# ScalarE evicts the high part of the attention terms ahead of the result, in a fused two-layer graph attention kernel

## The chip, the cores and the metric

The kernel runs on one core of one Trainium2 chip. The metric is the device time of one execution in microseconds (us); lower is better. The core has a matrix engine (TensorE, PE in the rows), a vector engine (VectorE, DVE), an activation engine (ScalarE, ACT), a general engine (GpSimd, POOL) and a queue engine that issues the DMAs (SyncE, SP). Each engine runs its own stream of instructions in order; they meet through semaphores.

## The reference, cut to what matters

Two attention layers over 128 graphs of 64 nodes with 384 features, each followed by a residual and a layer norm. The change lies in the second layer, whose logits are sums of one term by row and one by column:

```python
x = _layernorm(x + _L0_gnn_ref(x, ..., adj))            # 6 heads, softmax, Wf
# second layer, 12 heads of 32
h = jnp.einsum('bnd,ade->bane', feat_in, W)
th = jnp.tanh(h)
attn_src = jnp.einsum('bane,aeo->bano', th, w_src)      # the terms
attn_dst = jnp.einsum('bane,aeo->bano', th, w_dst)
attn = attn_src + jnp.swapaxes(attn_dst, 2, 3)          # the logits
attn = jnp.where(attn >= 0, attn, 0.2 * attn)
attn = jax.nn.softmax(jnp.where(~adj[:, None], -999.0, attn), axis=-1)
feat_out = jax.nn.elu(jnp.einsum('banm,bame->bane', attn, h) + b)
gate = jax.nn.sigmoid(feat_in @ H_w.T + H_b)
x = _layernorm(x + gate * feat_out + (1.0 - gate) * feat_in)   # the result
```

## The kernel before, in words

The 8192 tokens go in 32 chunks of 256 (four graphs), and five chunks are in flight: in step T the first layer's scores are made for chunk T, its output for chunk T - 1, the second layer's projection, terms and gate for chunk T - 2, its logits, softmax and product with the values for T - 3, and the last layer norm and the output for T - 4. Every engine has its own hand-written order of one step (the functions `step` of L332 on SP, L463 on POOL, L617 on ACT, L814 on VectorE and L904 on PE), and `steps` (L249) runs it: T = 0 to 5 as straight code, T = 6 to 29 as a loop of 12 passes with two steps each (where the values of the waits are computed in registers), T = 30 to 36 as straight code. Nothing but semaphores orders one engine against another; a function `wait` names the semaphore and the count.

Products of fp32 operands are made from a high and a low half of each operand, in three matmuls (L877 to L879). So an operand that comes out of PSUM is evicted twice: ACT copies it as the high part, VectorE subtracts that copy for the low part.

The work around the change, in one step:

- PE: ... the projection with wf (first layer), then for chunk T - 2 six small matmuls with `w_terms` that give the terms in bank 0 (L1003); 24 transposes of the probabilities of chunk T - 3 (L893); three gate products with `hw`, into banks 1, 0 and 1. The second one waits for `s_terms_lo`, since the terms lie in bank 0 (L1016); the third waits for the first `gate_out`, since both use bank 1 (L1018). Then the product of probabilities and values (L1030), and the next step.
- ACT: ... `exp0`, `tanh` twice, `result` twice (L604, it waits for POOL's `s_shift2`), `terms_high` (L562, it waits for the terms of L1003), `probs1_out` four times (L586, for the transposes), `gate_out` three times (L568, for the gate products). The next step begins with `below_zero` (L592), which waits for L1030, and the exponential behind it (L598).
- VectorE: ... `first_probs1` (L774), the residual, `terms_low` (L735, it waits for `terms_high`), sums and statistics of the first layer.
- POOL: ... `sub0` (L409), then from the statistics of the last layer norm the inverse deviation (L453) and `shift` (L461), which `result` uses.
- SP: the output's DMA (after both halves of `result`), and behind it in the queue `exchange`: it waits for both parts of the terms, writes them to `terms_scratch` in HBM (L322) and reads them back as rows (`sum_right`, `sum_left`), from which PE makes the logits in the next step (L927). ACT's `slope` (L575) and VectorE's `leaky` (L747) work on these logits.

Of the kernel before, what the change touches and what calls it, by code (L numbers as in the profile page):

```python
# [6 lines left out]
def graph_attention_pair(nc, x_tok, x_feat, adj_heads, adj_nodes, wq, bq, wk, bk, wv, bv, wf, bf,  # L7
# [48 lines left out]
    with ctx:  # L56
# [147 lines left out]
        def rows_of(g):  # L204
            return pair[1][:, :, g * KT * N:(g + 1) * KT * N].rearrange("p h (f n) -> p h f n", n=N)

        def six(b):

            return b[:, 0:KT * P].rearrange("p (s n) -> p s n", n=N)

        def tokens_of(t, b):

            return t[:, :, :].rearrange("p f (g b n) -> p (f g) b n", b=2, n=N)[:, :, b, :]
# [4 lines left out]
        def wait(eng, s, T, on, k, per, n):  # L218

            if on(k):  # L220
                eng.wait_ge(s, upto(T, k, per, n))
# [22 lines left out]
        def wait_dma(eng, sems, T, par, on, k, times=1):  # L244

            for s, v in dma_count(sems, T, par, on, k, times):
                eng.wait_ge(s, v)
# [232 lines left out]
        def _(act):  # L480
# [10 lines left out]
            def x_high(T, par, on, k=-1):  # L491

                if on(k):
                    i = (par + k) % 2
                    wait_dma(act, s_x_in, T, par, on, k)
                    wait(act, s_v, T, on, k + 2, 2, 2)
                    act.activation(xh[i][:, :, :], xt[i][:, :, :], ACT.Copy).then_inc(s_xh, 1)

            def q_out(T, par, on, m):
                if on(0):  # L500
                    wait(act, s_qk, T, on, 0, 3, m + 1)
                    wait(act, s_s0, T, on, 1, 1, 1)
                    act.activation(qT[:, m, :], bank[1 - m % 2][:, 0:C], ACT.Identity, bias=bq_col[:, m:m + 1]).then_inc(s_qk_sb, 1)  # L503

            def k_out(T, par, on, m):
                if on(0):
                    wait(act, s_qk, T, on, 0, 3, m + 1)
                    wait(act, s_s0, T, on, 1, 1, 1)
                    act.activation(kT[:, m, :], bank[1 - m % 2][:, C:2 * C], ACT.Identity, bias=bk_col[:, m:m + 1]).then_inc(s_qk_sb, 1)

            def v_out(T, par, on, g):
                if on(0):
                    wait(act, s_v, T, on, 0, 2, g + 1)
                    wait(act, s_pv0, T, on, 2, 1, 1)
                    act.activation(v[par][:, g, :], bank[g][:, 0:D], ACT.Copy).then_inc(s_v_sb, 1)

            def exp0(T, par, on):
                if on(0):
                    wait(act, s_sub0, T, on, 0, 1, 1)
                    act.activation(s0_all(par), s0_all(par), ACT.Exp).then_inc(s_exp0, 1)  # L520

            def probs0_out(T, par, on, g):
                if on(1):
                    wait(act, s_t0, T, on, 1, 1, 1)
                    wait(act, s_pv0, T, on, 2, 1, 1)
                    act.activation(p0T[:, g, :, :, :].rearrange("p h j n -> p (h j) n"), six(bank[6 + g]), ACT.Copy).then_inc(s_t0_sb, 1)

            def ctx_high(T, par, on, g):
                if on(1):
                    wait(act, s_pv0, T, on, 1, 1, 1)  # L530
                    wait(act, s_wf, T, on, 2, 2, g + 1)
                    act.activation(tokens_of(ch, g), six(bank[6 + g]), ACT.Copy).then_inc(s_ch, 1)

            def x1_high(T, par, on, g):
                if on(2):
                    wait(act, s_x1t, T, on, 2, 1, 1)
                    wait(act, s_gate, T, on, 3, 3, 3)
                    act.activation(tokens_of(x1h, g), six(bank[2 + g]), ACT.Copy).then_inc(s_x1h, 1)

            def x1_out(T, par, on, g):  # L540
                if on(2):
                    wait(act, s_x1t, T, on, 2, 1, 1)
                    wait(act, s_z, T, on, 4, 1, 1)
                    act.activation(tokens_of(x1T[par], g), six(bank[2 + g]), ACT.Copy).then_inc(s_x1t_sb, 1)
# [7 lines left out]
            def tanh(T, par, on, g):  # L552
                if on(2):
                    wait(act, s_ht, T, on, 2, 1, 1)
                    wait(act, s_terms, T, on, 3, 1, 1)
                    act.activation(tokens_of(thT, g), six(bank[6 + g]), ACT.Tanh).then_inc(s_th, 1)

            def terms_high(T, par, on):
                if on(2):
                    wait(act, s_terms, T, on, 2, 1, 1)  # L560
                    wait(act, s_scratch, T, on, 3, 16 * KT, 16 * KT)
                    act.activation(terms[0:96, 0, :], bank[0][0:96, 0:C], ACT.Copy).then_inc(s_terms_hi, 1)  # L562
# [8 lines left out]
            def slope(T, par, on, part):  # L571
                if on(3):
                    wait(act, s_logit, T, on, 3, 2, part + 1)
                    wait(act, s_t1, T, on, 4, 2, 2)
                    act.activation(a1_half(part), logits(part), ACT.Copy, scale=ALPHA).then_inc(s_slope, 1)  # L575

            def exp1(T, par, on, part):
                if on(3):
                    wait(act, s_sub1, T, on, 3, 2, part + 1)
                    act.activation(a1_part(part), a1_part(part), ACT.Exp).then_inc(s_exp1, 1)  # L580
# [7 lines left out]
            def below_zero(T, par, on, g):  # L588
                if on(4):
                    wait(act, s_pv1, T, on, 4, 1, 1)  # L590
                    wait(act, s_u1, T, on, 5, 2, 2)
                    act.activation(tokens_of(el, g), six(bank[2 + g]), ACT.Relu,  # L592
                                   bias=b1_neg[:, :], scale=-1.0).then_inc(s_neg, 1)

            def exp_below(T, par, on):
                if on(4):
                    wait(act, s_neg, T, on, 4, 2, 2)
                    act.activation(el[:, :, :], el[:, :, :], ACT.Exp, scale=-1.0).then_inc(s_el, 1)  # L598

            def result(T, par, on, g):  # L600
                if on(4):
                    wait(act, s_shift2, T, on, 4, 1, 1)
                    wait_dma(act, s_out, T, par, on, 6)
                    act.activation(res[par][:, g, :].rearrange("p (f h n) -> p h f n", h=2, n=N), rows_of(g), ACT.Identity,  # L604
                                   bias=shift[:, g:g + 1], scale=rstd[1][:, g:g + 1]).then_inc(s_res, 1)

            def weights_high(T, par, on):
                if on(0) and not on(1):
                    for n in range(3, len(ORDER)):
                        high_half(n)  # L610
# [6 lines left out]
            def step(T, par, on):  # L617
                below_zero(T, par, on, 0)
                below_zero(T, par, on, 1)
                exp_below(T, par, on)  # L620
                q_out(T, par, on, 0)
                k_out(T, par, on, 0)
                slope(T, par, on, 0)
                slope(T, par, on, 1)
                x_high(T, par, on)
                q_out(T, par, on, 1)
                k_out(T, par, on, 1)
                q_out(T, par, on, 2)
                k_out(T, par, on, 2)
                weights_high(T, par, on)  # L630
                x1_high(T, par, on, 0)
                x1_high(T, par, on, 1)
                probs0_out(T, par, on, 0)
                x1_out(T, par, on, 0)
                x1_out(T, par, on, 1)
                v_out(T, par, on, 0)
                exp1(T, par, on, 0)
                probs0_out(T, par, on, 1)
                v_out(T, par, on, 1)
                ctx_high(T, par, on, 0)  # L640
                ctx_high(T, par, on, 1)
                exp1(T, par, on, 1)
                h_out(T, par, on, 0)
                h_out(T, par, on, 1)
                exp0(T, par, on)
                tanh(T, par, on, 0)
                tanh(T, par, on, 1)
                result(T, par, on, 0)
                result(T, par, on, 1)
                terms_high(T, par, on)  # L650
                probs1_out(T, par, on, 0, 0)
                probs1_out(T, par, on, 0, 1)
                probs1_out(T, par, on, 1, 0)
                probs1_out(T, par, on, 1, 1)
                gate_out(T, par, on, 0)
                gate_out(T, par, on, 1)
                gate_out(T, par, on, 2)
# [408 lines left out]
```

## Time and profile before

| | |
|---|---|
| three runs | 988.06, 985.0, 986.91 us; median 986.91 |
| profiled execution | 987.06 us, of which the span from first to last instruction is 984.5 |
| granted TensorE clock | 0.965 of full speed on average |
| PE busy | 892.7 us, 91% of the span |
| VectorE busy | 727.2 us, 74% |
| ScalarE busy | 619.7 us, 63% |
| GpSimd busy | 521.8 us, 53% |
| DMA | 47.40 MB, mean 48 GB/s |

Busy shares are means over the whole execution. The two views that are used below are the list of waits (who stood still, for whom, how often) and the timeline (one instruction or a merged group per row, with the idle time ahead of it and what ended it in brackets). In the timeline a step is recognised by its six matmuls of L1003.

### The profile page before, as it was taken

What the parts mean: (1) busy time and instruction counts of PE and PEld (TensorE: products, weight loads), DVE (VectorE), ACT (ScalarE), POOL (GpSimd) and SP (SyncE); (2) the same over time, 40 slices, a digit from 0 to 9 for tenths busy, and PEclk for the clock granted to TensorE, in tenths of its full rate; (3) what the DMA queues carried; (4) which work ended last, traced back from release to release, by engine and by line L of the source; (5) the groups of instructions that cost most, each with busy time, mean ns of one, the idle gap of its engine ahead of it and who ended that gap; (6) DMA issues with size and microseconds to landing.
All of it is one profiled execution on the core that took longest, in us unless ns stands there. A gap on an engine that the chain in (4) does not pass through costs nothing.

```text
span 984.5 us, 33474 instructions
## 1 busy us (share of the span) xinstructions
PE 892.7 (91%) x13094; PEld 809.3 (82%) x13094; DVE 727.2 (74%) x1229; ACT 619.7 (63%) x1256; POOL 521.8 (53%) x467
## 2 busy tenths in 40 slices
PE   4899999999999999999999999999999999996541
PEld 4788999888899898989898898888989898995531
DVE  2446787777888777778888787788878777886653
ACT  4345777666676776666667676666667666674442
POOL 4335655556556555565665555655655556544221
PEclk9999999999999999999999999999999999997675
DMA  7201121111111111111111111111111110100000
GB/s 206 82 22 38 40 58 57 56 56 37 36 39 51 55 55 55 55 37 37 35 55 55 55 55 55 37 36 36 55 55 55 55 55 21 39 22 4 23 21 33
DMA packets 51614, 47.40 MB, mean 48 GB/s; under 512 B 18800, under 2 KB 51440, under 8 KB 51568
## 3 DMA queue, kind: packets, MB, share of 16 engines
q1 hardware_dynamic: 51568, 46.76, 16.4%
q8 instruction: 32, 0.52, 0.2%
q14 instruction: 14, 0.11, 0.0%
HBM read 32.58 MB, written 14.16 MB: 47 GB/s over the span
## 4 chain that ended last, share of the span: by engine, by line
PE 47%; issue 21%; POOL 20%; DVE 5%; ACT 5%; DMA 0%; ACTq 0%; POOLq 0%; SPq 0%; DVEq 0%
PE pair L877 13%; PE pair L879 11%; PE pair L878 11%; POOL a L441 5%; PE pair L893 3%; POOL xl L403 3%; POOL xb L422 3%; POOL s L409 2%; POOL rstd L453 2%; PE pair L1030 2%; ACT p1T L586 2%; POOL a L446 2%; PE pair L958 2%; PE pair L927 1%; PE pair L971 1%
## 5 line engine op out<-in xcount | busy, mean ns | idle before, releaser
L441 POOL TENSOR_TENSOR a<-a,st 128x768 f32<-128x768 f32 x64 | 114.6, 1790 | 201.6 <-DVE st L759 201.6
L877 PE MATMUL pair<-xh,wq_hi 128*128 128x256 f32 x288 | 88.0, 305 | 20.4 <-POOL xl L403 13.0
L604 ACT ACTIVATE res<-pair,shift,rstd 128x384 f32<-128x384 f32 x64 | 39.6, 669 | 97.4 <-POOL shift L461 97.4
L781 DVE SCALAR_TENSOR_TENSOR u<-el,b_neg,pair 128x384 f32<-128x384 f32 x64 | 36.4, 612 | 83.2 <-ACT el L598 83.2
L877 PE MATMUL pair<-x1h,hw_hi 128*128 128x256 f32 x288 | 87.4, 304 | 10.0 <-DVE terms L735 7.7
L503 ACT ACTIVATE qT<-pair,bq_col 128x256 f32<-128x256 f32 x96 | 45.7, 476 | 72.5 <-PE pair L879 72.4
L879 PE MATMUL pair<-xh,wq_lo 128*128 128x256 f32 x288 | 81.1, 281 | 0.0
L877 PEld LDWEIGHTS pair<-xh,wq_hi 128*128 128x128 f32 x288 | 54.8, 190 | 32.0 <-issue 30.5
L878 PE MATMUL pair<-xl,wq_hi 128*128 128x256 f32 x288 | 81.0, 281 | 0.0
L877 PE MATMUL pair<-xh,wk_hi 128*128 128x256 f32 x288 | 81.0, 281 | 0.0
L878 PE MATMUL pair<-xl,wk_hi 128*128 128x256 f32 x288 | 80.7, 280 | 0.0
L879 PE MATMUL pair<-xh,wk_lo 128*128 128x256 f32 x288 | 80.7, 280 | 0.0
L878 PE MATMUL pair<-x1l,hw_hi 128*128 128x256 f32 x288 | 80.0, 278 | 0.0
L879 PE MATMUL pair<-x1h,hw_lo 128*128 128x256 f32 x288 | 79.9, 277 | 0.0
L877 PE MATMUL pair<-w_hi,x1h 128*128 128x384 f32 x192 | 70.1, 365 | 8.1 <-POOL x1l L436 8.1
L428 POOL TENSOR_TENSOR ve<-mv,eps_first 128x2 f32<-128x2 f32 x32 | 6.3, 197 | 128.8 <-DVE mv L723 128.8
L877 PE MATMUL pair<-wf_hi,ch 128*128 128x384 f32 x192 | 69.1, 360 | 2.6 <-issue 2.6
L877 PEld LDWEIGHTS pair<-x1h,hw_hi 128*128 128x128 f32 x288 | 54.0, 187 | 20.3 <-DVE terms L735 10.5
L764 DVE TENSOR_REDUCE st<-a 128x12 f32<-128x768 f32 x64 | 60.6, 947 | 13.0 <-ACT a L580 12.9
L753 DVE COPY_PREDICATED_SCALAR a<-no_edge,masked_val 128x768 f32 x64 | 70.0, 1093 | 0.1
L414 POOL TENSOR_TENSOR s<-s,st 128x768 f32<-128x768 f32 x32 | 56.5, 1765 | 24.8 <-DVE st L700 24.8
L446 POOL TENSOR_TENSOR a<-a,st 128x768 f32<-128x768 f32 x32 | 47.2, 1475 | 41.0 <-DVE st L769 40.9
(128 smaller groups left out, 3142.5 us busy)
## 6 DMA issues: line engine op xcount, KB each, us to landing
xt<-x_feat SPq DMA_DIRECT2D x32, 384.0 KB, 3.4
xtok<-x_tok SPq DMA_DIRECT2D x32, 384.0 KB, 3.2
out<-res SPq DMA_DIRECT2D x32, 384.0 KB, 2.5
terms_scratch<-terms SPq DMA_DIRECT2D x96, 16.0 KB
adj<-adj_heads SPq DMA_DIRECT2D x32, 32.0 KB, 3.1
adj<-adj_nodes SPq DMA_DIRECT2D x64, 16.0 KB, 2.7
sum_left<-terms_scratch SPq DMA_DIRECT2D x64, 12.0 KB
sum_right<-terms_scratch SPq DMA_DIRECT2D x32, 24.0 KB
```

What stands on the lines that cost most here:

```text
L403: pool.tensor_tensor(xl[i][:, :, :], xt[i][:, :, :], xh[i][:, :, :].bitcast(F32), ALU.subtract).then_inc(s_xl, 1)
L414: pool.tensor_tensor(s0_all(par), s0_all(par), stat0(par, 2), ALU.mult).then_inc(s_p0, 1)
L441: pool.tensor_tensor(a1_part(part), a1_part(part), stat1(0, part), ALU.subtract).then_inc(s_sub1, 1)
L446: pool.tensor_tensor(a1_part(1), a1_part(1), stat1(2, 1), ALU.mult).then_inc(s_p1b, 1)
L503: act.activation(qT[:, m, :], bank[1 - m % 2][:, 0:C], ACT.Identity, bias=bq_col[:, m:m + 1]).then_inc(s_qk_sb, 1)
L604: act.activation(res[par][:, g, :].rearrange("p (f h n) -> p h f n", h=2, n=N), rows_of(g), ACT.Identity, bias=shift[:, g:g + 1], scale=rs ...
L753: dve.copy_predicated(a1[:, j, :], no_edge[:, :].unsqueeze(1).broadcast_to([P, J1 // 2, C]), masked_val[:, :].unsqueeze(2).broadcast_to([P ...
L764: dve.tensor_reduce(stat1_out(1, part), a1_part(part), AX.X, ALU.add).then_inc(s_sum1, 1)
L781: dve.scalar_tensor_tensor(tokens_of(u, g), tokens_of(el, g), b1_neg1[:, :], six(bank[2 + g]), ALU.add, ALU.max).then_inc(s_u1, 1)
L877: pe.matmul(out_ap, lh, rh, start=(k == 0), stop=False)
L878: pe.matmul(out_ap, lh, rl, start=False, stop=False)
L879: mm = pe.matmul(out_ap, ll, rh, start=False, stop=(k == KT - 1))
```

## The change

In ACT's step the call of `terms_high` goes from behind the two calls of `result` to ahead of them. No function changes, no instruction is added or left out, and every wait keeps its semaphore and its count; the other engines' orders stay.

```diff
@@ -645,9 +645,9 @@
                 exp0(T, par, on)
                 tanh(T, par, on, 0)
                 tanh(T, par, on, 1)
+                terms_high(T, par, on)
                 result(T, par, on, 0)
                 result(T, par, on, 1)
-                terms_high(T, par, on)
                 probs1_out(T, par, on, 0, 0)
                 probs1_out(T, par, on, 0, 1)
                 probs1_out(T, par, on, 1, 0)
```

## Rows read from the trace of the kernel before

**Rows 1.** List of waits, PE, whole span; us in total, times, longest us.

```profile
PE pair L877 <- DVE terms L735: 7.7, 14, 1.1
...
PE pair L927 <- DMA sum_left<-terms_scratch: 5.1, 4, 2.7
```

**Rows 2.** Whole span: ACT's waits for L1003, and what `terms_low` waited for.

```profile
ACT terms L562 <- PE pair L1003: 7.9, 7, 3.1
...
  ACT terms L562: 33.5, 25
```

**Rows 3.** Timeline, step T = 18; start us, us, engine, line, operation, idle before.

```profile
517.45 0.63 PE L1003 MATMUL pair<-thT,w_terms 128*32 128x256 f32 x6
517.87 1.23 ACT L604 ACTIVATE res<-pair,shift,rstd 128x384 f32<-128x384 f32 x2 [2.71 <-POOL shift L461]
519.00 0.37 ACT L562 ACTIVATE terms<-pair 96x256 fp32r<-96x256 f32 x1
519.26 1.62 ACT L586 ACTIVATE p1T<-pair 128x384 f32<-128x384 f32 x4
520.75 1.00 ACT L568 ACTIVATE gate<-pair,hb_half 128x256 f32<-128x256 f32 x2
521.29 0.19 PEld L877 LDWEIGHTS pair<-x1h,hw_hi 128*128 128x128 f32 x1 [0.26 <-ACT gate L568]
522.53 1.17 PE L1030 MATMUL pair<-p1T,h 64*32 64x64 f32 x96
```

**Rows 4.** Timeline, step T = 19 (the loop's second half).

```profile
544.97 0.63 PE L1003 MATMUL pair<-thT,w_terms 128*32 128x256 f32 x6
545.92 0.20 POOL L461 TENSOR_TENSOR shift<-zero,ve 128x2 f32<-128x2 f32 x1
546.23 1.24 ACT L604 ACTIVATE res<-pair,shift,rstd 128x384 f32<-128x384 f32 x2 [3.49 <-POOL shift L461]
547.62 1.62 ACT L586 ACTIVATE p1T<-pair 128x384 f32<-128x384 f32 x4
547.76 0.42 DVE L735 TENSOR_TENSOR terms<-pair,terms 96x256 fp32r<-96x256 f32 x1 [1.66 <-ACT terms L562]
548.24 0.39 PE L877 MATMUL pair<-x1h,hw_hi 128*128 128x256 f32 x1 [0.51 <-DVE terms L735]
550.88 1.17 PE L1030 MATMUL pair<-p1T,h 64*32 64x64 f32 x96
```

**Rows 5.** Timeline, step T = 4, straight code ahead of the loop.

```profile
123.12 0.20 POOL L461 TENSOR_TENSOR shift<-zero,ve 128x2 f32<-128x2 f32 x1
123.35 1.24 ACT L604 ACTIVATE res<-pair,shift,rstd 128x384 f32<-128x384 f32 x2 [1.31 <-POOL shift L461]
124.21 0.63 PE L1003 MATMUL pair<-thT,w_terms 128*32 128x256 f32 x6
124.90 0.38 ACT L562 ACTIVATE terms<-pair 96x256 fp32r<-96x256 f32 x1 [0.31 <-PE pair L1003]
...
128.94 1.17 PE L1030 MATMUL pair<-p1T,h 64*32 64x64 f32 x96
```

**Rows 6.** Timeline, step T = 32, straight code behind the loop, and the next logits.

```profile
911.71 0.41 SPq L349 DMA_DIRECT2D out<-res  x1
912.12 0.38 ACT L562 ACTIVATE terms<-pair 96x256 fp32r<-96x256 f32 x1 [0.44 <-PE pair L1003]
913.02 2.03 SPq L322 DMA_DIRECT2D terms_scratch<-terms  x3
...
921.97 0.95 DVE L747 TENSOR_TENSOR a<-a,pair 128x768 f32<-128x768 f32 x1 [0.44 <-ACT a L575]
```

**Rows 7.** Timeline, POOL and VectorE: `sub0` and `edge_bias`, T = 19 and T = 30.

```profile
539.61 1.49 POOL L409 TENSOR_TENSOR s<-s,st 128x768 f32<-128x768 f32 x1
539.72 1.53 DVE L675 TENSOR_SCALAR bias_m<-adj 128x256 f32<-128x256 uint8 x1
...
849.43 0.28 DVE L675 TENSOR_SCALAR bias_m<-adj 128x256 f32<-128x256 uint8 x1
```

## The prediction

> **What bounds the kernel now.** I read the page first (TensorE, PE, is busy 91% of the span, ScalarE, ACT, 63%), then the waits of PE and ACT, then the timeline of single steps, since the change only matters around one point of a step. A step here is one pass T of the hand-written order, on 256 tokens. I measure inside it from t, the start of the first of the six matmuls that make the terms (L1003). From there PE has fixed work: the terms, the 24 transposes of the second attention's probabilities, three gate products and then the matmuls of L1030, whose start I call pv1. Where PE waits for nothing, pv1 comes 4.73 us after t (128.94 - 124.21) [rows 5].
>
> The list of waits says what is not covered: PE stands 14 times, 7.7 us together, before the second gate product, which may start only when VectorE has taken the low part of the terms [rows 1]. VectorE waits for the high part in 25 steps, and ACT itself waits for the terms in 7 [rows 2]. So there are three kinds of step, told apart by when POOL's `shift` for the result ends:
>
> - Early shift: the 7 steps in which ACT waits for PE's terms, all unrolled ones. In T = 2 and 3 there is no result yet; T = 4, 5, 30, 31 and 32 are left. `shift` ends 0.89 us before t, the result is done at 124.59 and the terms start at 124.90; PE waits for nothing [rows 5].
> - Near shift: 11 steps (25 - 14), the even ones of the loop from T = 8 on. `shift` releases the result 0.42 after t, the terms are evicted behind it at 1.55, although their matmuls began at 0. pv1 is at 5.08 (522.53 - 517.45) [rows 3].
> - Late shift: 14 steps, 13 of the loop and T = 33. `shift` ends 1.15 after t. ACT waits 3.49 us for it with the terms long there. PE waits 0.51 us for the low part, and pv1 is at 5.91 (550.88 - 544.97) [rows 4].
>
> The second wait of PE is easily overlooked: the third gate product writes the bank of the first, so it waits for ACT's first `gate_out`. In the near step it was released by that and nothing else (0.26 us) [rows 3]. `gate_out` stands in ACT's order behind result, terms and the four evictions of L586. **So what ACT does up to L586 sets pv1, in all loop steps: 1.49 us from L586 to `gate_out` (520.75 - 519.26), 1.78 from there to pv1 (522.53 - 520.75)** [rows 3].
>
> **The change, part by part.** Nothing is added or removed: 32 evictions of 0.37 us pass 2 x 0.56 us of result. ACT's instructions run in order, so a step in which the terms are late now holds the result up, and one in which the shift is late no longer holds the terms up.
>
> *Near-shift steps.* In front of the result now stands the wait for the terms. Outside the loop ACT starts them 0.69 after t (124.90 - 124.21) [rows 5]. In the loop the same engine needs longer from a release: 0.11 from the end of `shift` to the result (546.12 to 546.23) [rows 4] against 0.03 outside (123.32 to 123.35) [rows 5]. I add the 0.08: 0.77. The terms then hold the engine for 0.26 (519.00 to 519.26), the two results for 1.13 (517.87 to 519.00) [rows 3]. L586 starts at 0.77 + 0.26 + 1.13 = 2.16 instead of 1.81, and pv1 moves with it: +0.35. Bounds: +0.27 without the 0.08, +0.45 with it twice. 11 x 0.35 = +3.85 us (2.97 to 4.95). Here the low part of the terms is had sooner, and that is worth nothing, since PE did not wait for it.
>
> *Late-shift steps.* The terms slip into the 3.49 us of idle time, the result starts at 1.26 as before, L586 follows it at 2.39 instead of 2.65 [rows 4]. PE's wait of 0.51 for the low part is gone, but the next wait is right behind it: `gate_out` starts at 2.39 + 1.49 = 3.88, pv1 comes at 5.66 instead of 5.91. The gain is the eviction's own 0.26, not the wait: -0.26 x 13 = -3.38 us (-0.20 to -0.30 each: -2.6 to -3.9).
>
> *Early-shift steps.* The result, until now done while the terms are still being made, moves behind them: 0.69 + 0.26 + 1.13 puts L586 at 2.08, `gate_out` at 3.57 and pv1 at 5.35 instead of 4.73: +0.62. Before, PE covered all of ACT's work here; this cover is gone. Four such steps (T = 4, 5, 30, 31): +2.48 us (2.0 to 3.0, with 0.5 and 0.75 each). The fifth, T = 32, has the SP queue behind it as well. SP sends the result's output ahead of the terms' exchange through HBM. There the output went out at 911.71 and the exchange at 913.02, when the low part was ready; PE's longest wait for the rows that it brings, 2.7 us, comes right after [rows 1], then ACT's slope waits for the logits, and VectorE 0.44 for that [rows 6]. With the terms at 912.12 as before the result ends near 913.6, its DMA takes 0.41 to issue, and the exchange starts near 914.2. That step costs +1.2 (0.62 if it is covered, 1.3 at most).
>
> *T = 33* is of the late kind: -0.26. In the loop the exchange is pushed back too (in near steps some 0.4, of which 0.35 goes along with pv1); none of the four waits of PE for these rows [rows 1] lies in the loop, so I take it as covered, at nothing, and the bound is a rival below.
>
> *What does not move.* `shift` is the end of a chain that starts anew in each step with the previous pv1 (eviction, exponential, then VectorE and POOL almost without a gap). Nothing in it depends on the terms of its own step, so its distance to pv1 stays and the kinds of step stay as they are. VectorE's later work (sums, statistics, reciprocal) comes earlier, in late steps by up to the 1.66 us that it now waits for the terms [rows 4], and ends in idle time.
>
> Sum: 3.85 - 3.38 + 2.48 + 1.2 - 0.26 = +3.9 us (1.4 to 6.4) against the profiled execution's own 987.06 us, of which 984.5 are the span. The median of the three runs is 986.91, so I expect 990.8 (988.3 to 993.3).
>
> **One rule weighed.** In late steps POOL starts the subtraction of L409 at 539.61, VectorE the mask of L675 at 539.72, and that mask takes 1.53 us; where VectorE came first it took 0.28 [rows 7]. The Trainium skill (SBUF — State Buffer, "Who interferes with whom") says that VectorE, in its modes that use two ports, and GpSimd share a port pair that whoever issues first holds for its whole instruction. The trace agrees with 1.53 against 0.28. By this rule a change that moves one of the two by over 0.11 us would move `shift`; that is the second rival.
>
> **The rivals.**
> - *Faster: the wait for the low part is the whole bound of the late steps.* Then all 7.7 us of it go [rows 1], and what is lost outside the loop (3.7) and in near steps (3.85) stays or is partly covered; without the latter 987.06 - 7.7 + 3.7 - 0.26 = 982.8. For it speaks that this is the one wait on the list that the change takes away. It decides by whether `gate_out` ends before the third product's turn, in an unhindered step at 3.5 (4.73 [rows 5] less that product's 1.24, 521.29 to 522.53 [rows 3]). Against it: `gate_out` starts at 3.88 even after the change. 9%.
> - *No change: the order of L409 and L675 flips in late steps.* `shift` would end 1.25 us sooner there, behind it the terms are the bound: L586 at 2.16 against 2.65, -0.49 x 13 = -6.4 instead of -3.4, in sum +0.9, 987.8 by the median. For it: a margin of 0.11 us [rows 7]. Against it: both hang on the previous pv1. 10%.
> - *Slower still: the exchange is not covered in the loop.* SP now has it behind a later output DMA; if the logits wait for it by 0.2 us in each of the 24 loop steps, +4.8: 995.6. Against it: no such wait in the loop now [rows 1]. 9%.
>
> **How the numbers follow.** My forecast has 72%. A measurement of this kernel can tell about 0.3%, 3.0 us, from no change; the forecast's 3.9 lies close to that, so of its 72 I give 54 to slower by more than that and 18 to within it. With the rivals: slower 0.63, within 0.28 (18 + 10), faster 0.09. The range takes the forecast's own bounds and the flipped order: 987.0 to 993.5; outside are the fast rival and the late exchange.
>
> **What would show it.** In near steps L586 starts 2.1 to 2.2 us after t and ACT waits for L1003, in 11 more steps than now. In late steps the wait of PE for the low part is gone, and one for `gate_out` of about 0.8 us stands before the third gate product. pv1 is 5.4 after t in near steps, 5.66 in late and 5.35 in early ones. The prediction is wrong if pv1 in late steps falls below 5.5, if the shift moves against the previous pv1, or if PE waits for the rows inside the loop.

## The result, and the profile after

The changed kernel takes 990.38 us, median of 7 runs (986.9 to 991.22), beside 985.0 us for the kernel before (7 runs, 984.53 to 988.06): ratio 1.0042, 95% interval 1.0025 to 1.0059. By the ratio it is slower by 4.1 us (2.5 to 5.8), clear of no change by little; the medians lie 5.4 us apart. The forecast was +3.9 us. The profiled execution has a span of 988.3 us against 984.5, at the same granted clock of 0.965.

What PE waited for has changed its name. The list of waits of PE in the changed kernel (us in total, times, longest) no longer has VectorE's low part of the terms, which stood there with 7.7 us [rows 1]; it has ACT's `gate_out`, with more:

```profile
PE pair L877 <- ACT gate L568: 16.9, 31, 1.4
...
PE pair L927 <- DMA sum_left<-terms_scratch: 7.3, 4, 3.0
```

The two sums, -7.7 and +16.9, are not the price of the change: part of the wait for `gate_out` stood in the kernel before too, under the weight loads (the section on the prediction shows that row). All four waits for the rows of the exchange lie outside the loop, one ahead of it and three behind it, as before.

And ACT now waits for the terms in all 32 steps, where it waited in 7 [rows 2]:

```profile
ACT terms L562 <- PE pair L1003: 94.6, 32, 3.1
```

The timeline of the same near-shift step, T = 18, answers to [rows 3]: the terms start 0.77 after t (518.61), the result behind them although `shift` had ended at 518.93, L586 at 2.16 and L1030 at 5.45:

```profile
518.61 0.63 PE L1003 MATMUL pair<-thT,w_terms 128*32 128x256 f32 x6
518.73 0.20 POOL L461 TENSOR_TENSOR shift<-zero,ve 128x2 f32<-128x2 f32 x1
519.38 0.38 ACT L562 ACTIVATE terms<-pair 96x256 fp32r<-96x256 f32 x1 [3.06 <-PE pair L1003]
519.66 1.22 ACT L604 ACTIVATE res<-pair,shift,rstd 128x384 f32<-128x384 f32 x2
520.77 1.62 ACT L586 ACTIVATE p1T<-pair 128x384 f32<-128x384 f32 x4
522.26 0.85 ACT L568 ACTIVATE gate<-pair,hb_half 128x256 f32<-128x256 f32 x2
522.80 0.39 PE L877 MATMUL pair<-x1h,hw_hi 128*128 128x256 f32 x1 [0.41 <-ACT gate L568]
524.06 1.17 PE L1030 MATMUL pair<-p1T,h 64*32 64x64 f32 x96
```

In the late-shift step T = 19, which answers to [rows 4], the low part of the terms is made at 1.19 after t instead of 2.79, and PE does not wait for it. It waits instead at the next product, 0.66 us, for `gate_out`; L1030 comes at 5.68 instead of 5.91:

```profile
546.49 0.63 PE L1003 MATMUL pair<-thT,w_terms 128*32 128x256 f32 x6
547.26 0.38 ACT L562 ACTIVATE terms<-pair 96x256 fp32r<-96x256 f32 x1 [3.00 <-PE pair L1003]
547.68 0.42 DVE L735 TENSOR_TENSOR terms<-pair,terms 96x256 fp32r<-96x256 f32 x1
547.75 1.24 ACT L604 ACTIVATE res<-pair,shift,rstd 128x384 f32<-128x384 f32 x2
548.88 1.63 ACT L586 ACTIVATE p1T<-pair 128x384 f32<-128x384 f32 x4
550.93 0.38 PE L877 MATMUL pair<-x1h,hw_hi 128*128 128x256 f32 x1 [0.66 <-ACT gate L568]
552.17 1.17 PE L1030 MATMUL pair<-p1T,h 64*32 64x64 f32 x96
```

And the straight step T = 4, which answers to [rows 5], where PE had waited for nothing:

```profile
124.09 0.63 PE L1003 MATMUL pair<-thT,w_terms 128*32 128x256 f32 x6
124.78 0.38 ACT L562 ACTIVATE terms<-pair 96x256 fp32r<-96x256 f32 x1 [2.86 <-PE pair L1003]
126.17 1.61 ACT L586 ACTIVATE p1T<-pair 128x384 f32<-128x384 f32 x4
128.20 0.39 PE L877 MATMUL pair<-x1h,hw_hi 128*128 128x256 f32 x1 [0.33 <-ACT gate L568]
129.44 1.17 PE L1030 MATMUL pair<-p1T,h 64*32 64x64 f32 x96
```

Step by step, pv1 measured from t in the two profiled executions (the distance from the first L1003 to the first L1030 of a step; within a row the steps differ by at most 0.05, and the last column adds up all of them):

| steps | how many | before | foretold | after | change x count |
|---|---|---|---|---|---|
| near shift (T = 8, 10, ... 28) | 11 | 5.08 | 5.43 | 5.45 | +4.0 |
| late shift (T = 6, 7, 9, ... 29) | 13 | 5.91 | 5.66 | 5.68 | -3.1 |
| T = 4, 5, 31, 32 | 4 | 4.73 | 5.35 | 5.35 | +2.5 |
| T = 30 | 1 | 4.73 | 5.35 | 5.49 | +0.8 |
| T = 33 | 1 | 6.60 | 6.34 | 6.48 | -0.1 |

The sum is +4.1 us; the spans differ by 3.8, the rest lies in the start of the execution (t of T = 3 at 97.08 before, at 96.95 after) and in the distances from pv1 to the next t.

### The profile page after: what moved, and what is told of

It is laid out like the page before. It is cut to its first block, busy times and chain, and to the rows that moved or that the text cites. A ratio compares the mean times of both kernels' runs of the same rounds, so it can differ in the third digit from the quotient of the medians.

```text
span 988.3 us, 33474 instructions
## 1 busy us (share of the span) xinstructions
PE 890.2 (90%) x13094; PEld 808.6 (82%) x13094; DVE 728.5 (74%) x1229; ACT 616.8 (62%) x1256; POOL 522.5 (53%) x467
## 4 chain that ended last, share of the span: by engine, by line
PE 48%; issue 21%; POOL 19%; ACT 5%; DVE 5%; DMA 0%; ACTq 0%; POOLq 0%; SPq 0%; DVEq 0%
PE pair L877 14%; PE pair L879 11%; PE pair L878 11%; POOL a L441 5%; PE pair L893 3%; POOL xl L403 2%; POOL xb L422 2%; ACT p1T L586 2%; PE pair L1030 2%; POOL rstd L453 2%; POOL s L409 2%; PE pair L958 2%; POOL a L446 2%; PE pair L927 2%; PE pair L971 2%
## 5 line engine op out<-in xcount | busy, mean ns | idle before, releaser
L562 ACT ACTIVATE terms<-pair 96x256 fp32r<-96x256 f32 x32 | 12.2, 380 | 94.6 <-PE pair L1003 94.6
L877 PE MATMUL pair<-wv_hi,xh 128*128 128x384 f32 x192 | 67.7, 352 | 0.0
```

What stands on the lines that cost most here:

```text
L877: pe.matmul(out_ap, lh, rh, start=(k == 0), stop=False)
```

## The experiments

Every kernel below was timed beside the kernel before on the same chip; the ratios are against that. The first four ran together, and the last four.

**1. The edit in the late-shift steps only.**

```diff
+                late = T == 33 if isinstance(T, int) else par == 1
+                if late:
+                    terms_high(T, par, on)
                 result(T, par, on, 0)
                 result(T, par, on, 1)
-                terms_high(T, par, on)
+                if not (late):
+                    terms_high(T, par, on)
```

> The terms go ahead of the result only in the loop's odd steps and in T = 33, elsewhere the order of before. Main theory (pv1 is set by when ACT reaches the first gate_out; in a step where shift comes last, the moved eviction fills idle time): pv1 5.66 to 5.70 after t in the odd steps instead of 5.91, 12 x -0.25 and -0.1 in T = 33, in sum -3.2 us against before (ratio 0.9968). Rival 1 (VectorE's low part is the whole bound of the odd steps): pv1 falls to 5.3 or less there, -7 us or more (0.993). Rival 2 (terms first costs wherever it stands, through the output and exchange behind it in SP's queue): not faster than before.

Measured: 984.75 us, ratio 0.9972 (0.9955 to 0.9989). In the odd steps pv1 was 5.64 to 5.67 after t (5.91 before), and PE's wait had moved, as in T = 19 here (the file's lines are 4 further down from L650 on):

```profile
543.35 0.63 PE L1007 MATMUL pair<-thT,w_terms 128*32 128x256 f32 x6
547.77 0.38 PE L881 MATMUL pair<-x1h,hw_hi 128*128 128x256 f32 x1 [0.65 <-ACT gate L568]
549.01 1.17 PE L1034 MATMUL pair<-p1T,h 64*32 64x64 f32 x96
```

So the same edit is a gain where `shift` comes last, and the gain is about the eviction's own time (0.24 to 0.30 us per step) and not the 0.51 us and more that PE had waited for the low part: rival 1 falls. Rival 2 falls too, the kernel is faster. In the execution that was traced, T = 30, which has the order of before here, was 1.04 slower; the section on the prediction says by what.

**2. The edit in all other steps.** The condition of 1 is turned round (`if not late:` ahead of the result, `if late:` behind it).

> The opposite half: the terms go ahead of the result everywhere but in the loop's odd steps and T = 33. Main theory: +0.36 in the 11 near-shift steps, +0.6 to 0.8 in the five straight ones T = 4, 5, 30, 31, 32, -0.27 in T = 6, in sum +7.0 us against before (1.007), and this and late_only together give the +3.8 of the whole change. Rival (the cost lies in the straight steps at the end alone): +3.5 us (1.0035).

Measured: 991.9 us, ratio 1.0048 (1.0029 to 1.0067). The forecast 1.007 lies just above the interval and the rival's 1.0035 inside it, so the time alone speaks for the rival. The trace decides against it: 7 near-shift steps rose by 0.33 to 0.37 each and the straight ones by 0.63 to 0.77, so the cost was not in the straight steps alone. Four of the eleven (T = 14, 16, 24, 26) fell into the late-shift kind (the last section shows how), and rose by 0.59 each. What took time back lies behind the loop: t came 23.77 after the previous pv1 in T = 32 (24.71 before) and 21.63 in T = 33 (22.62), 1.9 us together. Such shifts in these two steps come and go from one traced kernel to the next, and their cause is not shown. Expected was also that the two halves add up to the whole. By the ratios they give +2.0 us (-2.8 and +4.7) beside +4.1, by the spans of the profiled executions +3.8 (-2.0 and +5.8) beside +3.8; the intervals are too wide to say more.

**3 and 4. The first `gate_out` ahead of two of the evictions**, in the kernel before and in the changed one. It attacks the second wait alone and leaves the place of the terms.

```diff
                 probs1_out(T, par, on, 0, 0)
                 probs1_out(T, par, on, 0, 1)
+                gate_out(T, par, on, 0)
                 probs1_out(T, par, on, 1, 0)
                 probs1_out(T, par, on, 1, 1)
-                gate_out(T, par, on, 0)
```

> Before, and ACT's first gate_out goes from behind the four evictions of the probabilities to behind the second of them. Main theory (the third gate product waits for that gate_out): near-shift steps lose their wait, pv1 4.75 instead of 5.08; in late-shift steps the wait for the low part of the terms stays and is now the last one, pv1 about 5.5 instead of 5.91. -3.9 - 5.2 - 0.4 = -9.5 us against before (0.990). Rival (the low part is the whole bound): near steps gain, late ones nothing: -3.9 us (0.996).

> The same move of gate_out in the changed kernel. Main theory: with that wait gone the price of the late result is covered again in near-shift and straight steps (pv1 4.75), and the sooner low part is worth something in late-shift steps (pv1 about 4.95): -3.9 - 12.5 - 0.9 + 0.5 = -16.8 us against before (0.983), some 7 us below gate_early_before, so that the same edit changes its sign. Rival (the cost of terms first lies in the output's DMA and the exchange behind the later result): it stays some 4 us above gate_early_before.

Measured: in the kernel before 976.89 us, ratio 0.9893 (0.9869 to 0.9918); in the changed one 970.19 us, 0.9828 (0.9805 to 0.9851). The intervals do not meet. With the order of before, a late-shift step (T = 19) has its wait for the low part of the terms still, now as the only one, and pv1 at 5.51:

```profile
539.67 0.63 PE L1003 MATMUL pair<-thT,w_terms 128*32 128x256 f32 x6
542.93 0.39 PE L877 MATMUL pair<-x1h,hw_hi 128*128 128x256 f32 x1 [0.50 <-DVE terms L735]
543.06 0.48 ACT L568 ACTIVATE gate<-pair,hb_half 128x256 f32<-128x256 f32 x1
545.18 1.17 PE L1030 MATMUL pair<-p1T,h 64*32 64x64 f32 x96
```

With the terms first the view names no wait in the gate products of the same step, and pv1 is at 4.91 (`gate_out` ends at 3.62, just behind the third product's turn at 3.5):

```profile
537.02 0.63 PE L1003 MATMUL pair<-thT,w_terms 128*32 128x256 f32 x6
538.20 0.42 DVE L735 TENSOR_TENSOR terms<-pair,terms 96x256 fp32r<-96x256 f32 x1
540.15 0.49 ACT L568 ACTIVATE gate<-pair,hb_half 128x256 f32<-128x256 f32 x1
541.93 1.17 PE L1030 MATMUL pair<-p1T,h 64*32 64x64 f32 x96
```

Near-shift steps and the straight ones up to T = 32 stand at 4.73 in both kernels, but for the few that changed their kind in these executions (T = 26 and 30 in the first, T = 24 and 28 in the second, where four late-shift steps went the other way, to 4.73). So the edit that costs 4 us as it was made is worth 6 to 7 us once the wait behind it is out of the way (6.7 by the medians, 6.2 by the spans). The price of the later result was `gate_out`, and not the output's DMA or the exchange behind it. The exchange is not far off, though: in this last kernel the list of PE's waits names the rows 10 times instead of 4, six of them in or next to the loop (0.2 to 0.8 us each):

```profile
PE pair L927 <- DMA sum_left<-terms_scratch: 10.8, 10, 2.9
```

**5 and 6. `edge_bias` forward on VectorE**, to a place where POOL is idle, in both kernels. It attacks the lateness of `shift`: in VectorE's order the mask of `edge_bias` (L675) stands ahead of the statistics that `shift` is made from, and there it is held up behind POOL's subtraction (L409) [rows 7].

```diff
                 gated(T, par, on)
+                edge_bias(T, par, on)
                 mask1(T, par, on, 0)
 ...
-                edge_bias(T, par, on)
                 sum1(T, par, on, 1)
```

> Before, and VectorE's edge_bias goes forward to behind its call of gated, where POOL stands idle. Main theory (in the loop shift is late because edge_bias, behind sub0 on POOL, waits for it, 1.3 to 1.5 us against 0.28): edge_bias takes 0.28, shift ends before t in all loop steps, which turn into early-shift steps: pv1 4.73 to 4.80. 11 x -0.35 + 13 x -1.18 = -19 us against before (0.981). Rival (the shift's chain is held by the statistics of the last layer norm, not by edge_bias): shift moves by less than 0.3 us, not faster than before by over 3 us.

> The same move of edge_bias in the changed kernel. Main theory: shift is early in all steps, and there the result waits for the terms: pv1 5.45 in the loop, 5.35 outside, so 11 x 0.37 - 13 x 0.46 + 3.2 - 0.1 = +1.2 us against before (1.001); the terms ahead of the result then cost about 20 us (2%) against mask_mid_before, five times what they cost in the kernel as it is. Rival (the price of the edit does not hang on when shift comes): it stays 4 us above mask_mid_before.

Measured: in the kernel before 969.13 us, ratio 0.9826 (0.9799 to 0.9853); in the changed one 988.64 us, 1.0026 (1.0012 to 1.0041). The edit costs 19.5 us here, 2.0%, by the medians of the same chip. The line of L675 in the kernel before (duration in ns: shortest, median, longest)

```profile
L675 DVE TENSOR_SCALAR bias_m<-adj x32: 282/1322/1529, 13.5 to 849.4; 128x256 f32<-128x256 uint8 x32
```

reads with `edge_bias` forward

```profile
L675 DVE TENSOR_SCALAR bias_m<-adj x32: 231/286/291, 13.6 to 823.3; 128x256 f32<-128x256 uint8 x32
```

With that, `shift` ends 0.9 us before t in every step of the loop (before: 0.31 after it in near-shift steps, 1.15 in late-shift ones). In the order of before T = 19 then runs as the straight steps do, the result ahead of the terms without holding anything up, pv1 at 4.73:

```profile
535.41 0.19 POOL L461 TENSOR_TENSOR shift<-zero,ve 128x2 f32<-128x2 f32 x1
535.72 1.23 ACT L604 ACTIVATE res<-pair,shift,rstd 128x384 f32<-128x384 f32 x2 [1.47 <-POOL shift L461]
536.50 0.63 PE L1003 MATMUL pair<-thT,w_terms 128*32 128x256 f32 x6
537.27 0.38 ACT L562 ACTIVATE terms<-pair 96x256 fp32r<-96x256 f32 x1 [0.33 <-PE pair L1003]
541.23 1.17 PE L1030 MATMUL pair<-p1T,h 64*32 64x64 f32 x96
```

With the terms first the result waits for them although `shift` is long there, and pv1 is at 5.45 in all 24 loop steps:

```profile
545.00 0.20 POOL L461 TENSOR_TENSOR shift<-zero,ve 128x2 f32<-128x2 f32 x1
546.13 0.63 PE L1003 MATMUL pair<-thT,w_terms 128*32 128x256 f32 x6
546.90 0.38 ACT L562 ACTIVATE terms<-pair 96x256 fp32r<-96x256 f32 x1 [3.06 <-PE pair L1003]
547.18 1.22 ACT L604 ACTIVATE res<-pair,shift,rstd 128x384 f32<-128x384 f32 x2
550.32 0.39 PE L877 MATMUL pair<-x1h,hw_hi 128*128 128x256 f32 x1 [0.41 <-ACT gate L568]
551.58 1.17 PE L1030 MATMUL pair<-p1T,h 64*32 64x64 f32 x96
```

The price of the edit thus hangs on when `shift` comes, and both rivals fall. The gain of 5 stayed 2 us under the forecast. pv1 fell by all that was foretold (the step differences add up to -19.3), but t came 0.14 to 0.27 later after the previous pv1 in the odd steps of the loop and in T = 4, 5, 6 and 30 (2.2 us over all steps, though T = 32 and 33 came 0.7 sooner each); why is not shown. Experiment 6 has the same shift, 2.0 us, and lies above its forecast of 1.001.

**7 and 8. Both moves**, in the kernel before and in the changed one.

> Before with both moves, edge_bias forward and the first gate_out behind the second eviction of the probabilities. Main theory: PE's order of one step without a wait is reached by mask_mid_before already, so only T = 33 gains 0.4: as mask_mid_before within 1 us (0.981). Rival (gate_out is still waited for somewhere in the loop): some us below it.

> The changed kernel with both moves. Main theory: the late result is covered (the probabilities' evictions start 2.1 to 2.2 after t, gate_out ends at 3.4, ahead of the third product's turn at 3.5), pv1 4.73: as mask_mid_gate_early_before within 1 us, so here the same edit is worth nothing. Rival (the exchange behind the later result delays the logits): some us above it.

Measured: 969.14 us, ratio 0.9816 (0.9784 to 0.9847), and 967.75 us, 0.9819 (0.9789 to 0.9848). The two cannot be told apart, nor from experiment 5, and pv1 is at 4.73 in every step of the loop in both. With `shift` early and `gate_out` early the place of the terms is worth nothing that can be measured. These two kernels are 1.8% faster than the kernel before; against experiment 6, the changed kernel with `edge_bias` alone moved, the second is 21 us faster.

## Why the prediction was right

*The place of the bound.* That what ACT does up to L586 sets pv1 held in all steps: in experiments 3 and 4, where only `gate_out` moved, the waits went as foretold, and in the changed kernel PE waits for it 31 times; besides the 0.26 us in [rows 3] two more rows of before point to it. The first is from the list of waits, under the weight loads and not under the matmuls: 25 times, once in each loop step and in T = 33. The second is from the late-shift step T = 19, where this wait comes 1.4 us behind that for the low part:

```profile
PEld pair L877 <- ACT gate L568: 7.1, 25, 0.3
549.65 0.19 PEld L877 LDWEIGHTS pair<-x1h,hw_hi 128*128 128x128 f32 x1 [0.30 <-ACT gate L568]
```

ACT's wait for the terms was foretold for 11 more steps; it stands in all of them, since in late-shift steps too ACT now reaches the terms ahead of `shift`. There it costs nothing.

*Near-shift steps.* Foretold +0.35 with L586 at 2.16; measured 2.16 and +0.37. The two terms that were put together from different rows both stand in the trace of after: the terms start at 0.77 in the loop, 0.69 outside, and hold the engine 0.28 (519.38 to 519.66).

*Late-shift steps.* Foretold -0.26 each, measured -0.23 to -0.28 (-3.1 instead of -3.4 over the 13), with PE's wait of 0.66 for `gate_out` in place of the 0.51 for the low part (foretold 0.8). This was the step on which the sign of the whole hung. Who reads only the list of waits sees 7.7 us that the edit takes away [rows 1] and forecasts a gain; those 7.7 us do go, but the next wait, which they had left at 0.30 in such a step, grows in their place.

*Straight steps.* +0.62 each as foretold. One term was too large: T = 32 was put at +1.2, for the exchange behind the later output, and cost 0.62. The exchange did start later (917.49, which is 2.74 after t, against 1.59), but its three writes were issued in 1.12 us instead of the 2.03 of [rows 6], which gave most of that back (why they were issued faster is not shown); VectorE's wait for the slope grew from 0.44 to 0.69 only, and t of T = 33 came 22.62 after pv1 in both. The other late output, ahead of T = 32, raised PE's wait for the rows there from 0.30 to 1.50, of which 0.14 reached t. So the third rival falls: in the loop PE did not wait for the rows, and behind it little came through. One was too small: T = 30 moved by 0.76, since there `shift` went from 0.89 before t to 1.06 after it.

*What does not move.* That the steps keep their kinds was right in the loop and wrong in T = 30. The cause is the pair of [rows 7], between whose two instructions no semaphore stands. In T = 30 of before VectorE's mask started at 849.43, 0.02 us ahead of POOL's subtraction. In the changed kernel POOL was first (the first row is from before, the others from after):

```profile
849.45 1.60 POOL L409 TENSOR_TENSOR s<-s,st 128x768 f32<-128x768 f32 x1
851.17 1.48 POOL L409 TENSOR_TENSOR s<-s,st 128x768 f32<-128x768 f32 x1
851.22 1.57 DVE L675 TENSOR_SCALAR bias_m<-adj 128x256 f32<-128x256 uint8 x1
```

The edit is not needed for it: in experiment 3, where the terms have the order of before in all steps, POOL was first in T = 30 too, and in experiment 1, where T = 30 has it. Whether the edit makes it likelier is not shown, as one execution of each kernel was traced. The share of the second rival that is true is thus the mechanism, at another place. By the rule of the Trainium skill that the prediction weighed (SBUF — State Buffer, "Who interferes with whom"), the first to issue holds the shared port pair. The trace agrees in both directions: the mask took 0.28 where it was first and 1.32 to 1.57 where POOL was, and in those 27 steps of before and 28 of after it ended 0.15 us after the subtraction, whenever it had started; the subtraction took 1.58 to 1.60 instead of 1.46 to 1.49 where the mask was first by 0.01 to 0.03. Experiment 5, which takes the mask out of this place altogether, was worth 17 us in this kernel.

That nothing in the chain of `shift` depends on the terms of its own step was wrong in T = 33: there `shift` ended 2.05 after t instead of 1.91, and the step gained 0.12 instead of 0.26. With the low part made sooner, VectorE came sooner to its next instruction (L742), which started within 0.01 us of POOL's L459, and that took 0.34 instead of 0.20. In all five kernels in which T = 33 has the terms first, `shift` ended at 2.05 to 2.06, in the other five at 1.89 to 1.91.

*The sum.* +3.9 foretold, +3.8 in the span of the profiled execution, +4.1 by the ratio, +5.4 by the medians. That the measured 990.38 lies so near the 990.8 foretold owes something to the three runs it was counted from, whose median of 986.91 lies above the 985.0 of all seven. Part of how well the sum fits is luck as well: T = 32 was put 0.6 too high, and the other terms together 0.7 too low (0.2 each for the near-shift and the early-shift steps, 0.25 for the late-shift ones, 0.14 for T = 33).

## What to carry to other kernels

An instruction that goes ahead of another on an engine that works in order costs time where its own input is the later one, and gains time where the other's is; if both kinds occur in one program, count them from the timeline before summing. When an edit takes a wait away, look for the next wait of the same engine, and what it would release: here the 7.7 us that went were followed by 16.9 us at the very next product, a wait that the list of before had almost only under the weight loads (7.1 us, and 0.7 under the matmuls). And an edit that loses behind one wait can win once that wait is removed, so a pair of edits deserves a test where each alone does nothing or harm.

## What the runs showed of the hardware

One thing had not been expected: a pair of instructions on VectorE and POOL that starts within some 0.05 us was taken in either order, and each flip moved `shift` by 0.8 us or more. One such pair is that of T = 30 above. The other is POOL's inverse deviation (L453) and VectorE's `first_probs1` (L774, L778 in the files of experiments 1 and 2). In the kernel before, this pair is what tells the two kinds of loop step apart, which the prediction did not see. The mask stands behind the subtraction in both kinds (1.32 to 1.33 us in the near ones, 1.47 to 1.53 in the late ones). But in the 11 near-shift steps L453 starts 0.03 to 0.04 us ahead of `first_probs1` and takes 0.70 us. In the 13 late-shift steps of the loop POOL's chain comes 0.15 to 0.22 us later, L453 starts 0.11 to 0.18 us behind and takes 1.33 to 1.40, ending 0.56 us after `first_probs1` each time:

```profile
544.16 1.33 POOL L453 TENSOR_TENSOR rstd<-ve,power 128x2 f32<-128x2 f32 x1
```

In experiment 2 the step T = 12 had POOL first by 0.03 us, and L453 took 0.70 us:

```profile
349.02 0.70 POOL L453 TENSOR_TENSOR rstd<-ve,power 128x2 f32<-128x2 f32 x1
349.05 0.98 DVE L778 TENSOR_TENSOR a<-a,st 128x768 f32<-128x768 f32 x1
```

Two steps later VectorE was first by 0.04, L453 took 1.47, and T = 14 was a late-shift step:

```profile
405.66 0.95 DVE L778 TENSOR_TENSOR a<-a,st 128x768 f32<-128x768 f32 x1
405.70 1.47 POOL L453 TENSOR_TENSOR rstd<-ve,power 128x2 f32<-128x2 f32 x1
```

Part of the spread of some 4 us between the runs of the kernel before may come from such ties; that was not tested.

A second thing was read from two rows before and held everywhere: ACT's eviction of the terms starts 0.08 us later inside the loop than outside, 0.77 against 0.69 after t, in every step of the changed kernel.
